# A decoder layer on one core: the calls of four engines in another order, with fewer filler products

### What is the reference?

```python
def _L0_attn_ref(x, ...):
    residual = x
    xi = rmsnorm(x @ down_w + down_b, norm1_w)
    x1, x2 = (xi[..., :DIM_BR], xi[..., DIM_BR:])
    o1 = _branch(x1, WS[0], SHIFTS[0], qkv1_w, qkv1_b, proj1_w, proj1_b, rpb1, H_BR)
    o2 = _branch(x2, WS[1], SHIFTS[1], qkv2_w, qkv2_b, proj2_w, proj2_b, rpb2, H_BR)
    xc = jnp.concatenate([o1, o2], axis=-1) @ up_w + up_b
    x = residual + xc
    h = rmsnorm(x, norm2_w)
    ffn = jax.nn.gelu(h @ ffn_w1 + ffn_b1, approximate=False) @ ffn_w2 + ffn_b2
    return x + ffn
...
x = x + _L0_attn_ref(_layernorm(x, axis=-1), ...)
x = x + _L0_xattn_ref(ctx_1024, _layernorm(x, axis=-1), L0_xattn_Wq)
x = x + _L0_ffn_ref(_layernorm(x, axis=-1), ...)   # shared expert + top 2 of 8
```

### What does the change do?

The functions stay as they are, and so do the real calls; the four lists of calls are in another order, and TensorE's list has 19 products of zeros in place of 51. The core of the diff, TensorE's early list first, then VectorE's, ScalarE's and GpSimd's:

```diff
@@ tensor @@
             xi_rows(1)
-            idle_first(4)
-            idle_narrow(1)
-            idle_narrow(1)
-            idle_first(1)
             channels(1, 0)
-            idle_narrow(1)
             channels(0, 0)
             idle_first(1)
             qkv_rows(1, 0, 0, 10)
             qkv_rows(1, 0, 10)
-            idle_first(4)
+            query_centre()
+            qkv_rows(0, 0, 0, 5)
             channels(0, 1)
-            qkv_rows(0, 0, 0, 5)
+            channels(1, 1)
             qkv_rows(0, 0, 5)
-            channels(1, 1)
+            idle_second(1)
+            proj_up()
             idle_first(1)
-            idle_wide(1)
-            idle_wide(1)
-            idle_first(1)
-            idle_first(1)
-            query_centre()
-            proj_up()
-            idle_wide(1)
             qk_sum(1, 0, 0)
             qk_sum(1, 0, 1)
-            idle_second(1)
             qk_sum(0, 0, 0)
             qk_sum(0, 0, 1)
-            idle_second(1)
-            idle_second(1)
-            idle_first(2)
             keys(1)
             keys(0)
             qkv_rows(1, 1, 0, 10)
+            idle_keyed(1)
             scores_side(1)
-            idle_keyed(1)
-            idle_keyed(1)
+            qkv_rows(0, 1, 0, 5)
+            idle_keyed(2)
+            scores_side(0)
             qkv_rows(1, 1, 10)
-            scores_side(0)
-            qkv_rows(0, 1, 0, 5)
             value_sum(0, 0)
+            idle_scored(1)
             value_sum(1, 0)
+            v_rows()
             qkv_rows(0, 1, 5)
-            v_rows()
+            idle_scored(1)
             out_columns(1, 0)
...
             router_logits(0)
             hidden_begin(0, 0, 0)
+            hidden_end(0, 0, 0)
             hidden_begin(0, 0, 1)
-            idle_joined(1)
-            hidden_end(0, 0, 0)
             hidden_end(0, 0, 1)
-            idle_joined(5)
+            idle_joined(3)
             h_columns(1, 0)
-            idle_added(2)
             hidden(0, 1, 0)
...
@@ vector @@
             win_margins(1)
+            win_margins(0)
             x_moments(0)
-            win_margins(0)
             x_moments(1)
             xi_squares(0)
+            xi_norm(0)
             xi_squares(1)
-            xi_norm(0)
             window_cols20()
+            xs_begin()
             xi_norm(1)
-            xs_begin()
-            bias_low()
+            w1_low(0)
             window_product(1, 0)
             window_pairs(1, 0)
+            w1_low(1)
+            bias_low()
             window_product(0, 0)
-            w1_low(0)
             window_pairs(0, 0)
...
             window_scores(1, 1)
             xp_norm(0, 0)
+            window_scores(0, 1)
             xp_norm(0, 1)
             window_weighted(1, 1)
             value_add(1, 1)
             x1_moments(0, 0)
             x1_moments(0, 1)
-            window_scores(0, 1)
...
@@ scalar @@
             half_copy()
             downc_copy()
+            w1_high()
             bias_split()
+            wqc_copy()
+            qkv_copy(1, 0)
             window_cols(0, 0)
-            qkv_copy(1, 0)
             window_cols(0, 1)
             window_cols(1, 1)
             qkv_copy(0, 0)
-            w1_high()
-            wqc_copy()
+            window_exp(1, 0)
+            k_copy()
+            window_exp(0, 0)
+            g_copy()
+            qkv_copy(1, 1)
             pu_copy()
-            window_exp(1, 0)
-            window_exp(0, 0)
-            k_copy()
-            qkv_copy(1, 1)
-            g_copy()
             ox_copy(1, 0)
...
@@ gpsimd @@
             rstd1_pow(0)
+            narrow()
             rstd1_pow(1)
             xn_tiles()
             rstd2_pow(0, 0)
+            xs_add(0, 0)
             rstd2_pow(0, 1)
-            xs_add(0, 0)
             xs_add(0, 1)
-            narrow()
```

More of the change, by code:

```diff
@@ L919, in _ @@
             qkv_copy(0, 0)
-            w1_high()
-            wqc_copy()
-            pu_copy()
-            window_exp(1, 0)
-            window_exp(0, 0)
-            k_copy()
-            qkv_copy(1, 1)
-            g_copy()
+            window_exp(1, 0)
[3 more added lines that the diff above has]
+            qkv_copy(1, 1)
+            pu_copy()
             ox_copy(1, 0)
-            qkv_copy(0, 1)
             ox_copy(0, 0)
             ot_copy(1, 0)
+            qkv_copy(0, 1)
+            ot_copy(0, 0)
             v_copy()
-            ot_copy(0, 0)
             xc20_copy(0)
@@ L937, in _ @@
             window_exp(1, 1)
+            b2_high()
             hT_copy(0, 0)
@@ L943, in _ @@
             ffn_gelu(0, 1, 1)
+            window_exp(0, 1)
             x1T_copy(0, 0)
-            window_exp(0, 1)
             x1T_copy(0, 1)
@@ L955, in _ @@
             ox_copy(0, 1)
+            xc20_copy(1)
             ot_copy(0, 1)
-            xc20_copy(1)
             w2_high()
+            xfT_copy(0, 0)
             xf_high(0, 0)
-            xfT_copy(0, 0)
             xfT_copy(0, 1)
@@ L967, in _ @@
             moe_gelu(0, 0, 1)
-            b2_high()
+            ffn_gelu(1, 0, 0)
+            moe_high(0, 0, 0)
             moe_gelu(0, 1, 0)
-            ffn_gelu(1, 0, 0)
             ffn_gelu(1, 1, 0)
-            moe_high(0, 0, 0)
+            wT_copy(0)
+            w_split(0)
             moe_high(0, 0, 1)
             moe_gelu(0, 1, 1)
-            wT_copy(0)
-            w_split(0)
             moe_gelu(0, 2, 0)
@@ L982, in _ @@
             moe_high(0, 1)
+            moe_high(0, 2)
             pT_copy(4)
@@ L985, in _ @@
             moe_gelu(0, 3, 1)
+            pT_copy(5)
             moe_gelu(0, 4, 0)
-            pT_copy(5)
             moe_gelu(0, 4, 1)
             softmax(6)
-            moe_high(0, 2)
             moe_high(0, 3)
@@ L994, in _ @@
             moe_gelu(0, 5, 0)
+            moe_high(0, 4)
+            pT_copy(7)
             moe_gelu(0, 5, 1)
-            pT_copy(7)
-            moe_high(0, 4)
-            moe_high(0, 5)
             moe_gelu(0, 6, 0)
             moe_gelu(0, 6, 1)
-            xf_high(1, 0)
+            moe_high(0, 5)
             moe_gelu(0, 7, 0)
             moe_gelu(0, 7, 1)
+            moe_high(0, 6)
             xfT_copy(1, 0)
-            moe_high(0, 6)
             xfT_copy(1, 1)
+            xf_high(1, 0)
+            xf_high(1, 1)
             moe_gelu(0, 8, 0)
-            xf_high(1, 1)
             moe_gelu(0, 8, 1)
@@ L1015, in _ @@
             moe_gelu(1, 0, 1)
+            moe_high(1, 0)
             moe_gelu(1, 1, 0)
+            y_copy(0, 0, 4)
             moe_gelu(1, 1, 1)
-            moe_high(1, 0)
             moe_gelu(1, 2, 0)
@@ L1021, in _ @@
             moe_gelu(1, 3, 0)
+            moe_high(1, 1)
+            moe_gelu(1, 3, 1)
+            moe_high(1, 2)
             w_split(1)
[L1023 to L1026, removed]
             moe_gelu(1, 4, 0)
@@ L1031, in _ @@
             moe_high(1, 3)
-            y_copy(0, 0, 4)
             moe_high(1, 4)
+            moe_high(1, 5)
             moe_gelu(1, 6, 0)
             moe_gelu(1, 6, 1)
-            moe_high(1, 5)
             moe_gelu(1, 7, 0)
@@ L1040, in _ @@
             moe_gelu(1, 8, 0)
+            moe_gelu(1, 8, 1)
             moe_high(1, 7)
             moe_high(1, 8, 0)
-            moe_gelu(1, 8, 1)
             moe_high(1, 8, 1)
             y_copy(1, 0, 1)
+            gelu_table()
             y_copy(1, 1, 2)
@@ L1406, in _ @@
             window_product(1, 1)
+            window_values(1, 0)
             window_values(0, 0)
-            window_values(1, 0)
-            w1_low(1)
             w1_low(2)
@@ L1433, in _ @@
             row_max(3)
-            x2_tile(1)
             pT_copy(2)
             x2_moments(0)
+            x2_tile(1)
             window_values(0, 1)
-            x2_tile(2)
             x2_norm(0)
             x2_moments(1)
+            x2_tile(2)
+            x2_norm(1)
             x2_moments(2)
-            x2_norm(1)
             x2_tile(3)
+            x2_moments(3)
             x2_norm(2)
-            x2_moments(3)
             xc_add(1)
@@ L1448, in _ @@
             xp_add(1, 0)
-            w2_low(0)
             xf_low(0, 0)
@@ L1454, in _ @@
             router(0)
+            w2_low(0)
             w2_low(1)
@@ L1458, in _ @@
             x1_moments(1, 0)
+            row_max(4)
             moe_low(0, 0, 1)
-            row_max(4)
             moe_gate(0, 1)
+            moe_gate(0, 2)
             pT_copy(4)
@@ L1464, in _ @@
             moe_low(0, 1)
-            moe_gate(0, 2)
-            b2_low()
             pT_copy(5)
             x2_tile(4)
+            x2_moments(4)
             row_max(6)
+            x2_tile(5)
+            moe_low(0, 2)
+            x2_moments(5)
+            x2_norm(4)
             moe_gate(0, 3)
-            x2_moments(4)
+            pT_copy(6)
+            row_max(7)
             moe_gate(0, 4)
[L1473 to L1478, removed]
             moe_low(0, 3)
             x2_tile(6)
+            b2_low()
```

(98 more changed lines are left out.)

8 lines of the change are left out of this document (2 added, 6 removed).

### Where does the old version spend its time?

How to read it: one execution, slowest core, us unless ns; L and a number is a source line. 1 busy time by engine, 2 the same in 40 slices (tenths; PEclk the granted TensorE clock), 3 DMA queues, 4 the chain that set the end, 5 groups by cost and what they waited for, 6 DMA issues and landing times.

```text
span 171.5 us, 3168 instructions
## 1 busy us (share of the span) xinstructions
PE 158.3 (92%) x1124; PEld 119.6 (70%) x1129; DVE 140.6 (82%) x250; ACT 103.7 (60%) x186; POOL 48.8 (28%) x62
## 2 busy tenths in 40 slices
PE   0899999999999999799988999999999999999992
PEld 0736676557989656679964676786887878887861
DVE  3886688599996699998787985999888895999972
ACT  2122138343054357257696979796897689989641
POOL 7589995000000089600515012012415000000000
PEclk9999999999996999999999999999999999999999
DMA  5999000000000000000000009500000003841102
GB/s 148 368 306 399 13 4 0 0 6 4 0 0 0 0 4 2 0 0 0 4 0 2 2 10 272 216 0 0 2 4 0 0 0 105 257 137 31 31 0 61
DMA packets 5233, 10.23 MB, mean 60 GB/s; under 512 B 627, under 2 KB 2287, under 8 KB 4962
## 3 DMA queue, kind: packets, MB, share of 16 engines
q1 hardware_dynamic: 4902, 9.74, 17.2%
q10 hardware_dynamic: 316, 0.29, 0.6%
HBM read 9.47 MB, written 0.56 MB: 58 GB/s over the span
## 4 chain that ended last, share of the span: by engine, by line
PE 71%; DVE 15%; issue 4%; ACT 2%; POOL 2%; DMA 2%; POOLq 1%; DVEq 0%; ACTq 0%
PE ps L1530 63%; PE ps L1817 2%; DVE room L1173 2%; DMA x_sb<-in_x 2%; PE ps L1597 2%; POOL rstd L582 1%; DVE room L1180 1%; DVE sq L1225 1%; DVE st L1076 1%; POOL rstd L580 1%; POOLq L94 1%; DVE room L1358 1%; ACT sq L783 1%; DVE xcT L1210 1%; DVE room L1070 1%
## 5 line engine op out<-in xcount | busy, mean ns | idle before, releaser
L886 ACT ACTIVATE room<-ps,consts_sb 128x512 f32<-128x512 f32 x36 | 23.3, 682 | 1.2 <-PE ps L1530 0.7
L1370 DVE TENSOR_TENSOR low<-room,high 128x1024 fp32r<-128x1024 f32 (+1 forms) x20 | 22.1, 1112 | 2.3 <-ACT high L902 1.9
L902 ACT ACTIVATE high<-room 128x1024 fp32r<-128x1024 f32 (+1 forms) x20 | 19.1, 970 | 4.0 <-PE ps L1530 2.4
L580 POOL TENSOR_SCALAR rstd<-mv 128x1 f32<-128x1 f32 (+4 forms) x13 | 5.5, 425 | 44.2 <-DVE mv L1281 31.1
L1530 PE MATMUL ps<-zeros 128*128 128x512 bf16 x46 | 16.8, 467 | 0.6 <-issue 0.6
L1530 PE MATMUL ps<-xf_hi,w_hi 128*128 128x512 f32 x36 | 16.3, 452 | 0.0
L1358 DVE TENSOR_TENSOR room<-room,gates 128x1024 f32<-128x1024 f32 (+1 forms) x13 | 14.7, 1137 | 0.7 <-ACT room L886 0.7
L582 POOL TENSOR_TENSOR rstd<-rstd,minus_half 128x1 f32<-128x1 f32 (+4 forms) x18 | 14.7, 817 | 1.9
L1530 PE MATMUL ps<-high,w_hi 128*128 128x512 f32 x36 | 14.6, 406 | 0.0
L592 POOL TENSOR_SCALAR xn<-x_sb,mv,rstd 128x128 f32<-128x128 f32 x8 | 14.5, 1825 | 0.0
L1530 PE MATMUL ps<-xf_lo,w_hi 128*128 128x512 f32 x36 | 14.4, 403 | 0.0
(11 more groups left out here) (211 smaller groups left out, 376.9 us busy)
## 6 DMA issues: line engine op xcount, KB each, us to landing
gates<-gate_rows SPq DMA_DIRECT2D x12, 256.0 KB, 5.6
moe_w_sb<-in_moe_w SPq DMA_DIRECT2D x2, 1152.0 KB, 11.6
ffn_hids<-gate_rows SPq DMA_DIRECT2D x4, 256.0 KB, 3.9
pr<-in_ctx SPq DMA_DIRECT2D x1, 576.0 KB, 6.2
out<-acc SPq DMA_DIRECT2D x8, 64.0 KB, 1.6
ffn_hids<-in_bias SPq DMA_DIRECT2D x1, 434.7 KB
late_sb<-in_late SPq DMA_DIRECT2D x1, 404.0 KB, 10.7
x_sb<-in_x SPq DMA_DIRECT2D x1, 320.0 KB, 3.7
```

What stands on the lines that cost most here:

```text
L580: step(pool.tensor_scalar(dst, src, scale, eps, ALU.mult, ALU.add))
L886: act.activation(hidden_at(q), ps[:, z_bank(q), :], ACT.Gelu, bias=cols_sb[:, i:i + 1]).then_inc(moe_h_ready, 1)
L902: act.activation(split_part(high, h, e, a, z), hidden_part(h, e, a, z), ACT.Copy).then_inc(high_ready, 1)
L1370: dve.tensor_tensor(split_part(low, h, e, a, z), hidden_part(h, e, a, z), split_part(high, h, e, a, z).bitcast(F32), ALU.subtract).then_in ...
```

### What were the times without the change?

| | before |
|---|---|
| median of 3 runs (lowest, highest) | 170.68 us (170.41, 172.56) |
| span of the profiled execution (its own time is not listed apart) | 171.5 us |
| TensorE products busy | 158.3 us (92%), 1124 instructions |
| of these, products of zeros | 16.8 us, 46 in the records |
| VectorE busy | 140.6 us (82%) |
| ScalarE busy | 103.7 us (60%) |
| GpSimd busy | 48.8 us (28%) |
| chain that ended last | TensorE 71%, VectorE 15%, waiting for nothing shown 4% |

### What was expected?

The prediction took TensorE to carry almost the whole chain of waits up to about 40 us, with VectorE limiting the gain. Its terms, -1.7 - 0.8 - 0.6 + 0.5 = -2.6 us, gave 168.1 us, range 164.8 to 171.6 us.

### What happened to the run time?

Slower: a run takes 1.6% more time than it did.

The changed kernel takes 173.4 us (median of 4, 172.82 to 174.72) beside 170.55 us of the kernel before (median of 4, 170.08 to 172.56). The ratio is 1.016, with a 95% interval of 1.008 to 1.024: it is slower, by 2.85 us in the medians. The ratio compares only the executions within 1.5% of a kernel's fastest, so for a kernel whose times spread widely it need not be the ratio of the medians.

The account below looks back on a forecast made before the run.

Parts of the forecast that it names:

- The step that failed first: Expert stage: TensorE is busy 10.00 of 10 us without zero products to remove, so other orders win only 0.6 us.
- The second step: After the early zero products: new orders, such as the second window's scores ahead of its weighting, gain 0.8 us.
- The third step: Early TensorE: zero products from 24.82 and 33.48 us delay real products by 2.57 us; two thirds, 1.7 us, are won.
- VectorE limits how much of this survives: Early part, 20 to 40 us: VectorE's products and pair sums feed the score sums; it idles only 3.09 us.
- +0.5 us was charged: TensorE's clock: with fewer fillers, a fall like that between 50 and 60 us may come elsewhere; 0.5 us loss.
- the rival: Early stage: lower TensorE clock for some 6 us costs about 3 us, ending at 172.5 us; slower by over 2%: 0.12.

### Why was the prediction wrong?

I forecast 168.1 us, faster by 2.6 us; the change made the kernel slower, 173.4 beside 170.55 us.

**The main cause is the new order of the calls: the expert stage takes 1.85 us longer, and the way from the first key product to it 1.29 us.** The first of these: from the first transposition of the second half's FFN to the end of the last addition the stage took 75.05, 75.1, 74.99, 75.0 and 75.04 us in five traces with the old order, and 76.90, 76.93 and 76.90 us in three with the new one, however early or late TensorE's clock had come up before. (A sixth with the old order, in which the granted clock was still 0.5 as the stage began, took 75.37 us.) With only this stage's lists changed it took 76.93 us, with only the earlier lists changed 74.99 us. That is 1.85 of the 2.85 us between the medians. The times of that kernel alone would not show it (170.78 us in the median of four executions from 169.33 to 174.69 us), since the clock moves them by more; and by the lowest times, 167.1 us before, 169.33 us with the stage alone changed and 171.1 us with the earlier lists alone changed, the early part costs more than the stage. So the stage's 1.85 us are steady, and the early part's share depends in part on which clock an execution gets. The stage's loss does not come from more work, as the real calls are the same. The traces show the chain of the cross attention falling behind: in the kernel before, in the execution of 167.56 us, ScalarE copies its column block of the fifth tile's transposed weights (on ScalarE's timeline, L827) and the router's weights of the second half (L855) here:

```profile
102.61 0.28 ACT L827 ACTIVATE prT<-ps 128x128 f32<-128x128 f32 x1 [0.88 <-PE ps L1817]
...
135.14 0.59 ACT L855 ACTIVATE wT<-ps 9x512 f32<-9x512 f32 x1 [0.41 <-PE ps L1856]
```

With this stage alone as changed, here, behind two splits of expert products (L902) that stand ahead:

```profile
104.43 2.20 ACT L902 ACTIVATE high<-room 128x1024 fp32r<-128x1024 f32 x2 [0.77 <-DVE room L1358]
106.62 0.28 ACT L827 ACTIVATE prT<-ps 128x128 f32<-128x128 f32 x1
...
139.72 0.59 ACT L855 ACTIVATE wT<-ps 9x512 f32<-9x512 f32 x1 [1.16 <-PE ps L1856]
```

Counted from the stage's start (87.94 and 90.56 us), the copy moves from 14.67 to 16.06 us and the router's weights from 47.20 to 49.16 us; from there to the end both need about the same, 27.9 and 27.8 us. So 1.4 us are lost ahead of the copy, and 0.6 us between the copy of the eighth tile (at 30.62 and 31.98 us) and the router's weights. Most of the first loss is there on TensorE already when those splits begin. From the chain of work that ended last (start, length, engine, line, count), in the first trace of the kernel before:

```profile
102.84 3.71 PE ps L1530 x13
106.55 0.47 PE ps L1817 x4
```

And in the changed kernel:

```profile
101.15 4.40 PE ps L1530 x16
105.55 0.44 PE ps L1817 x4
```

The transpositions of the fifth tile's weights (L1817) start 12.82 us after the stage's start before and 14.04 us after, 1.22 us later: the products ahead of them begin 0.53 us later, and there are three more of them, as the new list puts `hidden(0, 4, 0)` there (4.40 for 3.71 us). With the first third of the stage put back as it was, both the copies of the fifth and sixth tile came at their old times again; the stage as a whole took 78.98 us, since at the seam of the two orders TensorE waited 2.28 us for VectorE and the clock fell. With ScalarE's list alone put back in the stage it took 83.9 us. So the two places of the loss are known. What each call in them costs was read from traces and not tried by moving one call alone.

**The step that failed first: "other orders of the same products can win only small gaps, 0.6 us".** I saw TensorE busy for 10.00 of 10 us and took that as a floor from which an order could only gain. Busy time hides waits, because the recorded durations overlap: in the stage it rose from 73.97 to 75.23 us with the order, for the same real products. (The stage also had two products of zeros to remove, 0.59 us in the records.) The sign was wrong: +1.85 for -0.6 us.

**The second step: the new orders between the first scores and the experts, "I put at 0.8 us", as a gain.** They cost 1.29 us. From the first key product to the start of the expert stage the kernel took 57.74, 57.74 and 57.75 us in the three traces with the old order in which the granted clock stayed at 1.00 there, and 59.03, 59.04 and 59.03 us in the three with all early lists as changed, at 1.00 too but for a fall just ahead of the stage in the second. With the early lists of VectorE, ScalarE and GpSimd alone changed it was 59.30 us, so the loss does not need TensorE's new list. TensorE's timeline begins this way in the kernel before, the execution of 167.56 us:

```profile
30.20 1.88 PE L1530 MATMUL ps<-pr 128*128 128x512 f32 x4
```

And in the changed kernel:

```profile
32.48 1.88 PE L1530 MATMUL ps<-pr 128*128 128x512 f32 x4
...
44.22 3.62 PE L1530 MATMUL ps<-prod,first_sb 128*128 128x200 f32 x20 [1.14 <-ACT out_bias L728]
```

TensorE waits 1.14 us ahead of the sums of the second branch's weighted values. In the kernel's code these wait for ScalarE's `pu_copy`, eight copies and a bias. The old list has it ahead of the first exponentials, where it was done by 31.2 us; the new one has it behind two of them and three other copies, where it ended at 44.12 us. The same 1.14 us stand in all three traces with the new early lists. That this call alone makes the 1.29 us was not tried.

**The third step: the zero products ahead of the query centre and of the keys delay real work by 2.57 us, of which 1.7 us are won.** (The chain of waits runs through TensorE only from 13.1 us on; the loads, VectorE and GpSimd come ahead of that.) Against the trace that I read, the key product did come 1.86 us earlier (32.48 for 34.34 us). But that trace was not the kernel's usual case. Its span of 171.5 us was already above the median time of 170.55 us, and its products stood twice as far apart until about 28 us. Another execution of the same program, at the upper level from about 13 us, reached the key product at 30.20 us and the expert stage at 87.94 us, 5.8 us before the first trace, and took 167.56 us. In the three traces with all early lists as changed the stage began at 91.51, 92.49 and, with 17 zero products added, 96.81 us. So I measured the gain against an unlucky draw. From the median of 170.55 us, less 1.8 us outside the span, 2.7 us behind the last addition and 75.05 us of the stage, the kernel before enters the stage at about 91.0 us; the changed one, by 173.4 less 1.8, 2.7 and 76.90 us, at about 92.0 us. That is the other 1.0 us of the loss; with the early lists alone changed the kernel took 172.2 us, 1.6 us more than before. As the 1.29 us lie in it, some 0.3 us are left as the gain ahead of the key product, in place of 1.7 us; this is an estimate that leaves further falls of the clock aside.

**"VectorE limits how much of this survives" is not what the changed kernel's trace shows.** I left 3.09 us of room on it, read from the low-clock trace, and 1.10 us were left after the change. VectorE's timeline in the kernel before, the execution of 167.56 us:

```profile
18.28 3.49 DVE L1143 TENSOR_TENSOR prod<-qkv 128x3200 f32<-128x3200 f32 x1 [0.50 <-ACT qkv L705]
...
23.68 1.81 DVE L1143 TENSOR_TENSOR prod<-qkv 128x1600 f32<-128x1600 f32 x1
...
27.79 0.99 DVE L1159 TENSOR_REDUCE stat<-ps 128x40 f32<-128x800 f32 x1 [0.44 <-PE ps L1530]
```

In the low-clock trace of the same kernel:

```profile
31.94 0.99 DVE L1159 TENSOR_REDUCE stat<-ps 128x40 f32<-128x800 f32 x1 [2.27 <-PE ps L1530]
```

And in the changed kernel:

```profile
19.29 3.49 DVE L1143 TENSOR_TENSOR prod<-qkv 128x3200 f32<-128x3200 f32 x1 [0.53 <-ACT qkv L705]
...
24.70 0.94 DVE L1128 TENSOR_TENSOR w_lo<-moe_w_sb,w_hi 128x768 fp32r<-128x768 f32 x1
25.68 1.46 DVE L1113 TENSOR_TENSOR bias_parts<-ffn_hids,bias_parts 32x1200 fp32r<-32x1200 f32 x1
27.17 1.97 DVE L1143 TENSOR_TENSOR prod<-qkv 128x1600 f32<-128x1600 f32 x1
...
31.16 0.99 DVE L1159 TENSOR_REDUCE stat<-ps 128x40 f32<-128x800 f32 x1 [0.87 <-PE ps L1530]
```

Beside the first of these three traces the first product starts 1.0 us later, the second 3.5 us later, the first score maximum 3.4 us later. But much of that is TensorE's clock: in the low-clock trace of the old order the second product started at 25.79 us and the maximum at 31.94 us, so the changed kernel is 1.4 us later in the one and 0.8 us earlier in the other, and in all three the maximum waits for TensorE. Whether VectorE would be the limit in the changed kernel with the clock up early, no trace shows. What the new lists did take is its room: the 1.46 us of the bias's low part used to fill a wait ahead of the first product; now they stand between the two. ScalarE splits the bias later, too, behind the expert weights whose load it waits for until 14.48 us (ScalarE's timeline in the changed kernel):

```profile
14.48 2.13 ACT L719 ACTIVATE w_hi<-moe_w_sb 128x2304 fp32r<-128x2304 f32 x1 [8.83 <-DMA moe_w_sb<-in_moe_w]
16.51 1.62 ACT L691 ACTIVATE bias_parts<-ffn_hids 65x1712 fp32r<-65x1712 f32 x1
```

With the early lists of VectorE, ScalarE and GpSimd alone changed, and every zero product kept, the kernel took 174.35 us; with TensorE's early list alone changed, 171.79 us.

**The clock: +0.5 us was charged, and the rival named it: the thinner filling "drops TensorE to its lower clock level in the early stage", ending at 172.5 us.** The sign and the time were near the measured 173.4 us, but that is luck in good part, since 3.14 us of loss came from orders at a granted clock of 1.00. The price was also read off one state of the clock. In the three traces with all early lists as changed TensorE is mostly at its lower level until 29 us or later. The kernel before stayed there until about 28 us in one trace and only until about 13 us in another; 12 of its 44 executions took less than 169.5 us, and none of the 14 with all early lists changed came below 171.1 us. What settles it in a given execution was not found: without its first eight zero products the old order still had executions of 168.57 and 169.03 us, and 17 zero products added to the new order brought 178.81 us.

The Trainium skill, "TensorE: Matmul & The Clock Gate", section "What's actually happening", says that the count of slow products at the start differs between executions of the same kernel; the traces agree, with about 13 and 28 us as the end of the slow stretch. The same section puts the price of that at under 1% of a typical span; here the key product came at 30.20 and at 34.34 us, 2.5% of the shorter span of 165.8 us apart, and the measurement decides.

### What carries over to other kernels?

Compare the span of a profiled execution with the median time before reading prices from it: where the span alone exceeds the median, the trace is an unlucky draw, and a second trace of the same program is worth more than a longer reading of the first. Measure a stage by its first and last instruction, at the same granted clock: that held to 0.1 us across traces whose total times differ by many times that, and it found two losses that the total times hid. In a kernel of hand-ordered in-order lists, look up who waits for a call before moving it back: eight copies moved back on ScalarE held TensorE for 1.14 us. And undoing one engine's list alone says little: it made the stage 83.9 us, longer than with either order whole.

### What did the runs show of the hardware?

The same program ran between 167.1 and 174.95 us on one core. Its two traces, with spans of 165.8 and 171.5 us, differ in TensorE's clock: it came up at about 13 us in one and at about 28 us in the other, which put the first key product at 30.20 and at 34.34 us, and it fell once more near 52 us in the second, where the way from that product to the expert stage took 59.39 in place of 57.74 us. At the lower level seven products of 512 columns took 3.38 us in a row, and four of them at the upper level 1.04 us.

The granted clock of the profile can read 1.00 while the products run at the lower level: in the trace without the eight zero products it shows 1.00 from 10 to 15 us, while ten transpositions take 2.32 us there; five of them take 0.72 us at the upper level and 1.25 us at the lower one. So the distance between products has to be read beside it.

TensorE's clock fell in the first trace of the kernel before near 52 us although TensorE was recorded busy for 4.88 of 5 us there; in the second trace of the same program it did not.
